# A new order of work for the first batch, with the weight negations on ScalarE

### Which function is being tuned?

```python
xn = layernorm(x)
# recurrence
i, f, g = xn @ Wi.T, xn @ Wf.T, xn @ Wg.T
gate = sigmoid(f)
o = scan(o_t = gate * o_{t-1} + silu(i) * (1 - gate))
rec = (o * rsqrt(mean(o * o) + 1e-5) * gnorm_w * silu(g)) @ Wo.T
# routed part: 128 experts that are mixtures of 8 units
topk_p, topk_idx = top_k(softmax(xn @ w_router), 4)
basis = silu(xn @ w_gate) * (xn @ w_up)            # 8 units of 128
mixed = einsum(mix[topk_idx], basis)
routed = sum over 4 of coeff * (mixed @ w_down)
shared = (silu(xn @ shared_w_gate) * (xn @ shared_w_up)) @ shared_w_down
out = x + rec + routed + shared
```

### What does the change do?

In the first batch the halves of the statistics and of the normalising are ordered anew, warm-up transposes of TensorE are split into portions that wait for steps of the statistics, six more follow the first real transposes, and the copies on ScalarE are interleaved differently. The mean is subtracted directly, so the negated mean is gone. In all batches the whole of the transposed input (`xT`, for the router) is copied from PSUM by ScalarE; it was added up from its two parts by GpSimd. The negated high parts of the four routed weights and of the down weight are written by ScalarE; GpSimd wrote them before. The input of the second batch is loaded with the weights, and its statistics stand ahead of the scans of the first batch. GpSimd sums the squares ahead of the low parts. At the end of the last batch the last transpose of the mixed units stands between the two parts of the projection.

```diff
-    WARM_UP = 24
+    WARM_UP = (18, 6, 5)
+    BRIDGE = 6
...
         @block.sync
             sp.dma_start(sha_st[:], shared_w).then_inc(sha_loaded, 16)
+            sp.dma_start(x_sb[1][:], x_v[1]).then_inc(x_loaded[1], 16)
             for b in range(NB):
-                if b < LAST:
+                if 0 < b < LAST:
                     sp.wait_ge(gated_ready, b * DC + 1)
                     sp.dma_start(x_sb[(b + 1) % 2][:], x_v[b + 1]).then_inc(x_loaded[b + 1], 16)
...
         @block.gpsimd
-            def join(b, h):
-                pool.wait_ge(xlo_ready, b * 2 + h + 1)
-                s = tokens(h)
-                nc.gpsimd.tensor_tensor(xT[:, :, s], xT_hi[b % 2][:, :, s].bitcast(fp32),
-                                        xT_lo[b % 2][:, :, s].bitcast(fp32), ALU.add).then_inc(xT_ready, 1)
...
             def rou_rest(w):
-                pool.wait_ge(rouhi_loaded[w], 16)
-                nc.gpsimd.tensor_scalar(rou_lo[:, w], rou_hi[:, w].bitcast(fp32), -1.0, 0.0, ALU.mult,
-                                        ALU.add).then_inc(rouneg_ready, 1)
-                pool.wait_ge(rouneg_ready, w + 1)
                 nc.gpsimd.dma_start(rou_lo[:, w], routed_w[w], accum_op=ALU.add).then_inc(roulo_loaded[w], 16)
+            half_rstd(0)
             rou_round(0)
             rou_round(1)
-            join(0, 0)
+            half_rstd(1)
             rou_round(2)
             rou_round(3)
-            join(0, 1)
             nc.gpsimd.dma_start(down_hi[:], down_w).then_inc(downhi_loaded, 16)
             for w in range(2 * NU):
+                pool.wait_ge(rouneg_ready, w + 1)
                 rou_rest(w)
-            pool.wait_ge(downhi_loaded, 16)
-            nc.gpsimd.tensor_scalar(down_lo[:], down_hi[:].bitcast(fp32), -1.0, 0.0, ALU.mult,
-                                    ALU.add).then_inc(downneg_ready, 1)
             pool.wait_ge(downneg_ready, 1)
             nc.gpsimd.dma_start(down_lo[:], down_w, accum_op=ALU.add).then_inc(downlo_loaded, 16)
             for b in range(NB):
+                pool.wait_ge(state2_ready, b * DC + DC)
+                nc.gpsimd.tensor_tensor(sumsq, state2[:, 0], state2[:, 1], ALU.add).then_inc(sumsq_ready, 1)
                 for d in range(DC):
                     pool.wait_ge(gatedhi_ready, b * DC + d + 1)
                     low_part(gated_lo[:, d], gated[:, d], gated_hi[:, d], gatedlo_ready)
-                pool.wait_ge(state2_ready, b * DC + DC)
-                nc.gpsimd.tensor_tensor(sumsq, state2[:, 0], state2[:, 1], ALU.add).then_inc(sumsq_ready, 1)
...
         @block.scalar
+            def whole(b, h):
+                sc.wait_ge(xlo_ready, b * 2 + h + 1)
+                nc.scalar.activation(xT[:, :, tokens(h)], xt_ps[b][h][:].rearrange("p (k t) -> p k t", k=KC),
+                                     ACT.Copy).then_inc(xT_ready, 1)
+            def rou_negate(w):
+                sc.wait_ge(rouhi_loaded[w], 16)
+                nc.scalar.activation(rou_lo[:, w], rou_hi[:, w].bitcast(fp32), ACT.Copy, scale=-1.0).then_inc(rouneg_ready, 1)
...
                 if b == 0:
-                    for w in range(3):
-                        rec_high(w)
+                    rec_high(0)
+                    rec_high(1)
                     high(0, 0)
+                    rec_high(2)
+                    whole(0, 0)
                     high(0, 1)
                     sc.wait_ge(sha_loaded, 16)
                     nc.scalar.activation(sha_hi[:], sha_st[:], ACT.Copy).then_inc(shahi_ready, 1)
+                    whole(0, 1)
+                    rou_negate(0)
+                    rou_negate(1)
                     take_logits(0)
+                    for d in range(DC):
+                        forget(0, d)
                     for j in range(NT):
                         exps(0, j)
-                    for d in range(DC):
-                        forget(0, d)
+                    rou_negate(2)
+                    rou_negate(3)
                     for d in range(DC):
                         inputs(0, d)
                         outgate(0, d)
                     for d in range(DC):
                         shared_act(0, d)
+                    sc.wait_ge(downhi_loaded, 16)
+                    nc.scalar.activation(down_lo[:], down_hi[:].bitcast(fp32), ACT.Copy, scale=-1.0).then_inc(downneg_ready, 1)
                     take_chosenT(0)
                     for d in range(DC):
                         square(0, d)
+                    for d in range(DC):
                         gated_high(0, d)
...
+                if b == 0:
+                    unit_act(0, 0, 0)
                 for d in range(DC):
                     shared_high(b, d)
-                unit_act(b, 0, 0)
+                if b > 0:
+                    unit_act(b, 0, 0)
...
                 unit_act(b, 2, 1)
+                if b < LAST:
+                    whole(b + 1, 0)
+                    whole(b + 1, 1)
...
         @block.vector
                 if b == 0:
                     choose(0)
+                    stats(1)
                     recur(0, 0)
                     recur(0, 1)
                     gate(0, 0)
+                    gate(0, 1)
+                    coefs(0)
                     shared_mul(0, 0)
-                    coefs(0)
-                    gate(0, 1)
                     shared_mul(0, 1)
+                    basis_mul(0, 0, 0)
...
-                if b < LAST:
+                if 0 < b < LAST:
                     stats(b + 1)
...
                 residual(b, 2)
+                if b == LAST:
+                    mixed_low(b, 3)
+                    residual(b, 3)
                 finish(b, 2)
...
         @block.tensor
+            def warm_up(n):
+                for _ in range(n):
+                    nc.tensor.transpose(gate_ps[0][:, 0:P], ident[:], ident[:])
             pe.wait_ge(ident_ready, 2)
-            for _ in range(WARM_UP):
-                nc.tensor.transpose(gate_ps[0][:, 0:P], ident[:], ident[:])
+            warm_up(WARM_UP[0])
+            pe.wait_ge(bn_ready, 1)
+            warm_up(WARM_UP[1])
+            pe.wait_ge(rstd_ready, 1)
+            warm_up(WARM_UP[2])
             for b in range(NB):
                 if b == 0:
                     transposes(0, 0)
+                    warm_up(BRIDGE)
...
+                    pe.wait_ge(xlo_ready, 2)
                     shared(0, 1, 0)
+                    chosen_transpose(0)
                     pe.wait_ge(shaact_ready, 1)
                     shared(0, 1, 1)
-                    chosen_transpose(0)
-                    unit(0, 0, 0)
                     pe.wait_ge(mixw_steps, 6)
                     coef_sums(0)
+                    unit(0, 0, 0)
                     unit(0, 0, 1)
```

More of the change, by code:

```diff
@@ L87, in layer_kernel @@
         mv = sb("mv", [P, NT, 2])
-        negmean = sb("negmean", [P, NT])
         vareps = sb("vareps", [P, NT])
@@ L236, in layer_kernel, with moments_at @@
         router_ps = [aux] + [wide[0]] * LAST
-        def moments_at(b, k):
-            return k if b == 0 else 4 + (b - 1) * 2 + k
+        def moments_at(b, h):
+            return h + 1 if b == 0 else 2 + b
         def rstd_at(b, k):
@@ L282, in normalise, with half_rstd @@
             def normalise(b):
-                pool.wait_ge(moments_ready, moments_at(b, 1))
+                pool.wait_ge(moments_ready, moments_at(b, 0))
                 nc.gpsimd.tensor_tensor(rstd[:], vareps[:], neghalf[:], ALU.pow).then_inc(rstd_ready, 1)
-                pool.wait_ge(moments_ready, moments_at(b, 2))
                 wait_apart(pool, rstd_ready, rstd_at(b, 1))
                 for j in range(NT):
-                    nc.gpsimd.tensor_scalar(xn[:, j], x_sb[b % 2][:, j], negmean[:, j:j + 1], rstd[:, j:j + 1],
-                                            ALU.add, ALU.mult).then_inc(xn_ready, 1)
-            def join(b, h):
-                pool.wait_ge(xlo_ready, b * 2 + h + 1)
-                s = tokens(h)
-                nc.gpsimd.tensor_tensor(xT[:, :, s], xT_hi[b % 2][:, :, s].bitcast(fp32),
-                                        xT_lo[b % 2][:, :, s].bitcast(fp32), ALU.add).then_inc(xT_ready, 1)
+                    nc.gpsimd.tensor_scalar(xn[:, j], x_sb[b % 2][:, j], mv[:, j, 0:1], rstd[:, j:j + 1],
+                                            ALU.subtract, ALU.mult).then_inc(xn_ready, 1)
             def low_part(lo, whole, hi, done):
                 nc.gpsimd.tensor_tensor(lo, whole, hi.bitcast(fp32), ALU.subtract).then_inc(done, 1)
-            for h in range(2):
-                pool.wait_ge(moments_ready, moments_at(0, h * 2 + 1))
+            def half_rstd(h):
+                pool.wait_ge(moments_ready, moments_at(0, h))
                 nc.gpsimd.tensor_tensor(rstd[:, h * HT:(h + 1) * HT], vareps[:, h * HT:(h + 1) * HT], neghalf[:, 0:HT],
@@ L342, in _ @@
                     normalise(b + 1)
-                    join(b + 1, 0)
-                    join(b + 1, 1)
         @block.scalar
         def _(sc):
```

(37 more changed lines are left out.)

### Where does the old version spend its time?

How to read it: one execution, slowest core, us unless ns; L and a number is a source line. 1 busy time by engine, 2 the same in 40 slices (tenths; PEclk the granted TensorE clock), 3 DMA queues, 4 the chain that set the end, 5 groups by cost and what they waited for, 6 DMA issues and landing times.

```text
span 220.3 us, 3126 instructions
## 1 busy us (share of the span) xinstructions
PE 208.4 (95%) x1116; PEld 177.1 (80%) x1116; DVE 155.7 (71%) x392; ACT 82.5 (37%) x164; POOL 65.6 (30%) x75
## 2 busy tenths in 40 slices
PE   7399997799999999999999999999999999999993
PEld 7299875678889777888889778888889778888883
DVE  2678997966978594776978594776978593566764
ACT  2421946012223955222224955222224955221120
POOL 1558835571400008261400008261400008220000
PEclk9859999679999999999999999999999999999999
DMA  6677996000000020000000030000000000000001
GB/s 180 233 243 225 199 203 176 0 3 24 0 25 27 24 95 2 0 4 24 0 24 27 24 93 4 3 0 24 0 27 24 24 0 3 0 1 24 1 27 48
DMA packets 7040, 11.36 MB, mean 52 GB/s; under 512 B 1008, under 2 KB 5232, under 8 KB 7024
## 3 DMA queue, kind: packets, MB, share of 16 engines
q0 software_dynamic: 1440, 5.51, 10.5%
q1 hardware_dynamic: 5008, 5.51, 7.5%
q10 hardware_dynamic: 576, 0.14, 0.3%
HBM read 9.05 MB, written 2.10 MB: 51 GB/s over the span
## 4 chain that ended last, share of the span: by engine, by line
PE 70%; DVE 13%; ACT 6%; DMA 5%; issue 4%; SPq 1%; DVEq 0%
PE gate_ps L783 20%; PE up_ps L783 19%; PE proj L712 9%; PE wide L705 8%; DMA rec_st<-rec_w 3%; PE wide L728 2%; DVE si L531 2%; DVE state L535 2%; DMA x_sb<-x 2%; PE up_ps L712 2%; ACT L379 2%; PE aux L798 1%; DVE decay L541 1%; DVE chosen L547 1%; PE wide L720 1%
## 5 line engine op out<-in xcount | busy, mean ns | idle before, releaser
L409 ACT ACTIVATE act<-gate_ps 128x512 f32<-128x512 f32 x32 | 19.0, 596 | 81.6 <-PE gate_ps L783 81.6
L585 DVE SCALAR_TENSOR_TENSOR mixed<-basis,coef,mixed 128x128 f32<-128x128 f32 x112 | 43.0, 384 | 4.0
L570 DVE TENSOR_TENSOR basis<-act,up_ps 128x512 f32<-128x512 f32 x32 | 22.0, 687 | 24.6 <-ACT act L409 23.0
L298 POOL TENSOR_TENSOR gated_lo<-decay,gated_hi 128x512 fp32r<-128x512 f32 x8 | 10.1, 1285 | 75.6 <-ACT gated_hi L395 75.6
L783 PE MATMUL gate_ps<-rou_hi,xT_hi 128*128 128x512 f32 x64 | 27.5, 429 | 0.8 <-DVE basis L570 0.8
L783 PE MATMUL up_ps<-rou_hi,xT_lo 128*128 128x512 f32 x64 | 25.8, 403 | 0.0
L783 PE MATMUL gate_ps<-rou_lo,xT_hi 128*128 128x512 f32 x64 | 25.8, 403 | 0.0
L783 PE MATMUL gate_ps<-rou_hi,xT_lo 128*128 128x512 f32 x64 | 25.8, 403 | 0.0
L783 PE MATMUL up_ps<-rou_lo,xT_hi 128*128 128x512 f32 x64 | 25.8, 402 | 0.0
L783 PE MATMUL up_ps<-rou_hi,xT_hi 128*128 128x512 f32 x64 | 25.7, 402 | 0.0
L294 POOL TENSOR_TENSOR xT<-xT_hi,xT_lo 128x512 f32<-128x512 f32 x8 | 10.5, 1332 | 25.6 <-DVE xT_lo L504 25.6
(11 more groups left out here) (185 smaller groups left out, 473.5 us busy)
## 6 DMA issues: line engine op xcount, KB each, us to landing
rou_hi<-routed_w POOLq DMA_DIRECT2D x4, 512.0 KB, 4.4
rou_lo<-routed_w POOLq DMA_DIRECT2D x4, 512.0 KB, 6.0
out<-out_sb SPq DMA_DIRECT2D x16, 128.0 KB, 1.7
x_sb<-x SPq DMA_DIRECT2D x3, 512.0 KB, 3.6
rec_st<-rec_w SPq DMA_DIRECT2D x3, 256.0 KB, 6.7
down_hi<-down_w POOLq DMA_DIRECT2D x1, 640.0 KB, 4.2
down_lo<-down_w POOLq DMA_DIRECT2D x1, 640.0 KB, 7.4
x_sb<-x SPq DMA_DIRECT2D x2, 256.0 KB, 3.8
```

The lines of the kernel that those rows point to most:

```text
L298: nc.gpsimd.tensor_tensor(lo, whole, hi.bitcast(fp32), ALU.subtract).then_inc(done, 1)
L409: nc.scalar.activation(act[u][:], gate_ps[u][:], ACT.Silu).then_inc(act_ready[u], 1)
L570: nc.vector.tensor_tensor(basis[u][:], act[u][:], up_ps[u][:], ALU.mult).then_inc(basis_ready[u], 1)
L585: nc.vector.scalar_tensor_tensor(m[:], basis[u][:, k * P:(k + 1) * P], c, m[:], ALU.mult, ALU.add).then_inc(mix_steps, 1)
```

### How fast was the old version?

| what | value |
|---|---|
| median time (2 runs, 220.2 to 220.6) | 220.4 us |
| the profiled execution's own time | 222.1 us |
| its span | 220.3 us |
| mean granted TensorE clock | 0.969 |
| TensorE busy | 208.4 us (95%) |
| VectorE busy | 155.7 us (71%) |
| ScalarE busy | 82.5 us (37%) |
| GpSimd busy | 65.6 us (30%) |
| chain that ended last, TensorE's share | 70% |

### Did it help?

New time over old: 0.9681, so faster.

The changed kernel takes 212.97 us (median of 11 runs, 212.54 to 213.36). The kernel before, run beside it, takes 220.4 us (10 runs, 217.84 to 221.23). The ratio is 0.9681 with a 95% interval of 0.9654 to 0.9709 (the two medians alone give 0.966): faster by 3.2%. The profiled executions took 222.1 and 213.19 us, with spans of 220.3 and 211.4 us, so the two traces are 8.9 us apart, 1.5 us more than the medians. The traced execution of the kernel before counts as a slow run, 1.7 us above the median of its kernel and 2.0% above the fastest (217.84 us), so up to 1.5 us of what the two traces differ by belongs to that run.

The account below looks back on a forecast made before the run. The prediction held that the first batch's release of the routed units sets the end, TensorE being almost never idle from 41 us. Terms 3 + 2.5 + 1.5 + 0.5 = 7.5 us take 220.4 to 213.0 us, 8 in 10 between 209.8 and 217.0.

Parts of the forecast that it names:

- The first batch sets the end: TensorE is almost never idle from 41 us, so when the first batch lets routed units run unbroken sets the end.
- The wait, priced at 3 us: TensorE's pause between the first pair of units and the next, 36.64 to 41.27 us: about 3 us less waiting.
- The slow clock, priced at 2.5 us: TensorE's clock of 0.59 from 42 to 48 us: about 2.5 us saved as the pause shrinks below 1 us.
- The start, priced at 1.5 us after the negations: Router 2 to 3 us before its 18.06 us; 1.5 us of that lead left after ScalarE's negations.
- The tail, priced at 0.5 us: End of the last batch: the reordered tail may give 0.5 us.
- The rival that did not come: Routed weights land late behind early x, ScalarE's negations delay units, clock falls: about 223 us; no chance of its own given.

### Why was the prediction right, and where its reasons were not?

**The main cause.** The change is faster because TensorE is no longer held up for 4.6 us after the first pair of routed units and does not run at a clock of 0.59 after that. These two make 5.9 of the 8.9 us between the two traces. Two parts of the change bring them about: the new order of the first batch, and the move of work from GpSimd to ScalarE, which takes GpSimd out of VectorE's way. The new order alone, with all of that work left on GpSimd, took 216.26 us beside 220.56 us for the kernel before (2.0% less); the move alone, in the old order, took 222.22 us beside 221.6 us (nothing gained); both together take 212.97 us against 220.4 us (3.2% less). So the move pays only together with the new order. Taking only the early load of x, its statistics and the first product back cost 3.9 us by the medians (216.83 us), and taking only the negations back cost 3.3 us (216.26 us). Taking the stretched warm-up back cost 1.2 us (214.17 us).

**The first batch sets the end.** The prediction said so, and it holds: from the second mixed transpose on (the second time that TensorE transposes mixed units), the traces of the changed kernel and its five variants all need 165.2 us and both of the old order 166.1 us.

**The wait, priced at 3 us.** The pause between the first pair of units and the next shrank from 4.6 to 1.0 us, so this term was worth 3.6 us. It is no accident of one trace: the kernel before with only GpSimd's work moved has the pause as well (37.22 to 42.52 us). The reason given, an x that is loaded late and statistics that stand before the first product, is shown: with them back in their old places the product started at 37.16 us instead of 32.41. But it is only part of the reason. With x early and the negations on GpSimd, TensorE still stood 3.55 us, for VectorE's mixes.

**The slow clock, priced at 2.5 us.** From the unit after the pause to the first mixed transpose TensorE took 5.45 us before and 3.14 us after, 2.3 us less, with a granted clock of 1.00 in every window from 36 to 54 us. In the kernel before with only GpSimd's work moved the same stretch took 4.39 us, 1.3 us more than after, so what the slow clock costs differs from trace to trace. In the kernel with the negations on GpSimd, where TensorE stood 3.55 us, the window from 42 to 48 us shows 0.75 again.

**The start, priced at 1.5 us after the negations.** The last matmul of the first pair starts 2.1 us earlier (34.52 against 36.64 us). The prediction had the router 2 to 3 us earlier, because of the stretched warm-up and because the copies for the router no longer run on GpSimd; it is 3.4 us earlier (14.62 against 18.06 us). Of this, 1.3 us lies ahead of the first matmul of the recurrence (9.63 against 10.89 us): 0.6 us because the recurrence's weights landed earlier in this trace (ScalarE began to copy them at 8.38 against 8.99 us), which is chance as far as the runs show, and 0.6 us because one copy of 0.63 us on ScalarE no longer stands ahead of that matmul's input. The other 2.2 us lie between that matmul and the router (4.99 against 7.17 us), and there both reasons hold. With the old warm-up this stretch took 6.35 us, at a clock of 0.75 from 6 to 12 us, and with the sums back on GpSimd it took 5.59 us, against 4.97 us with only the negations on GpSimd: 1.4 and 0.6 us. In the old order, with sums and negations moved to ScalarE, it still took 7.08 us, so the 0.6 us too comes only with the new order.

**The step that was missing.** The prediction counted the negations as a cost for ScalarE alone. That cost is real: 2.00 + 1.99 + 1.32 = 5.3 us (5.5 was forecast), of which 3.05 us lie on the chain of waits. It did not count what they had cost VectorE. Where GpSimd negated, the copy of the keys, the decays and the chosen weights took 1.87 + 1.64 + 2.49 = 6.00 us, and without it 0.17 + 0.75 + 0.69 = 1.61 us. Those 4.4 us could be read in the trace of the kernel before, as instructions of one shape with two durations (the copy of the keys took 1.87 us in the first batch and 0.17 us in the others), and the prediction did not read them. Doing the five negations a second time on GpSimd, with the real ones left on ScalarE, stretched other VectorE instructions and took 215.13 us; of the 2.4 us between that trace and that of the changed kernel, 0.5 us stands ahead of the added work. By the prediction's own sum the negations on ScalarE cost 0.5 to 1.5 us, so that leaving them on GpSimd would have given 211.5 to 212.5 us; it gave 216.26 us.

The Trainium skill, page "SBUF — State Buffer", section "Who interferes with whom", says that VectorE and GpSimd share a pair of ports that the first to start holds for a whole instruction: a VectorE instruction with two inputs in SBUF (beside a GpSimd instruction that reads SBUF), or a `copy` or `tensor_scalar` in a mode that uses both ports, then waits until the other is done, and one with at most one input in SBUF outside those modes does not. The traces agree: the chosen weights (two inputs in SBUF) took 2.49 us beside a negation and 0.69 us alone, while the product of the units, whose second input is in PSUM, took 0.68 us with GpSimd subtracting beside it.

**The tail, priced at 0.5 us.** From the start of the last routed matmul to the end of the span it is 7.32 us (204.08 to 211.4) against 7.66 us (212.64 to 220.3), 0.34 us. Another 0.6 us lies between the second mixed transpose and that matmul; no run took it apart, but it is not the sums moved off GpSimd, since the stretch is the same length with them on either engine.

**The rival that did not come.** Routed weights that land late would have made ScalarE wait, and the time 223 us. Their landing did grow from 4.4 to 7.1 us (median from the issue), but the issues were earlier, and ScalarE began its first negation at 13.89 us without waiting.

So the sum of 7.5 us meets the 7.4 us of the medians in part by luck: it leaves out what the negations had cost VectorE, so the prediction took for a cost of 0.5 to 1.5 us what was worth 3.3 us, and 0.6 us of the start is the landing of weights. The traces, 8.9 us apart, put 2.1, 3.6, 2.3 and 0.9 us where the prediction had 1.5, 3, 2.5 and 0.5.

### What carries over to other kernels?

Before work moves from one engine to another, look for instructions of one shape that have two durations in the trace, and at what the neighbour ran at those times: work that looks hidden on GpSimd was paid for by VectorE. The chain shortened in front of a late load gained nothing here (222.22 us beside 221.6), and the load moved early gained less while the chain was long (216.26 us instead of 212.97), so two such parts are best tried as a square of four kernels and not summed. And an early event such as the router is best timed from the first matmul that has its inputs: the landing of a load alone moved that matmul by up to 1.3 us between traces of the new order.

### What was unexpected in the hardware?

- The loss goes both ways. With the negations on GpSimd, GpSimd's sum of squares, which began while VectorE ran its two gated products, took 1.70 us instead of 1.29 us.
- A VectorE instruction need not be large to be delayed: an addition on four columns took 2.25 us beside a negation, and 0.17 us alone.
- The changed kernel still pays on its longest chain. Its first four mixes took 1.19 + 2.04 us with GpSimd subtracting beside them, and the same mixes took 0.29 + 1.13 us in the kernel that loaded x late, where GpSimd was done by then.
- The same load of 512 KB of x took 4.07 us in the kernel before, but 7.03 us when the kernel before had its negations on ScalarE and 6.98 us when the changed kernel loaded x late. In these two it was issued 0.7 us after the accumulating load of the down weight; in the kernel before, 4.8 us after it. That this load is what slowed it was not tried by itself.
